# Two layers of graph attention: the second layer's groups taken two by two, with a ring of six

**Profile.** How to read it: one execution, slowest core, us unless ns; L and a number is a source line. 1 busy time by engine, 2 the same in 40 slices (tenths; PEclk the granted TensorE clock), 3 DMA queues, 4 the chain that set the end, 5 groups by cost and what they waited for, 6 DMA issues and landing times.

```text
span 546.0 us, 18284 instructions; the slowest of 8 cores (541.2 to 546.0 us)
## 1 busy us (share of the span) xinstructions
PE 485.2 (89%) x7394; PEld 384.5 (70%) x7394; DVE 484.4 (89%) x602; ACT 418.2 (77%) x539; POOL 36.3 (7%) x46
## 2 busy tenths in 40 slices
PE   2899879999999997777498999999999999999991
PEld 2899879999999997667355656666565655666551
DVE  1675999999999997999679998799987999799996
ACT  2686779999999899998269766797668886566550
POOL 2000000000000000000010021100211003020200
PEclk9999999999999998897789999999999999999996
DMA  6979543001000230145404634036220420000002
GB/s 178 304 223 280 215 157 98 4 23 22 2 22 4 82 105 13 35 125 155 155 0 167 163 137 157 2 78 205 101 83 1 95 64 1 1 2 2 2 1 78
DMA packets 9570, 48.37 MB, mean 89 GB/s; under 512 B 1288, under 2 KB 2312, under 8 KB 6416
## 3 DMA queue, kind: packets, MB, share of 16 engines
q1 hardware_dynamic: 9488, 47.21, 28.2%
HBM read 37.75 MB, written 1.06 MB: 71 GB/s over the span
## 4 chain that ended last, share of the span: by engine, by line
PE 59%; DVE 18%; issue 13%; ACT 6%; DMA 2%; DVEq 1%; SPq 0%; POOLq 0%; POOL 0%; ACTq 0%
PE bank L591 13%; PE bank L704 8%; PE bank L617 8%; PE bank L722 8%; PE bank L624 6%; PE bank L697 5%; DVE mask_space L1266 5%; PE bank L708 4%; PE bank L726 4%; ACT mask_space L938 2%; DVE mask_space L1259 2%; DMA mask_space<-in_W 2%; DVE mask_space L1082 2%; DVE mask_space L1089 2%; DVE mask_space L1075 1%
## 5 line engine op out<-in xcount | busy, mean ns | idle before, releaser
L938 ACT ACTIVATE mask_space<-bank,shift 128x1024 f32<-128x1024 f32 x128 | 142.7, 1117 | 58.7 <-PE bank L708 44.5
L1266 DVE TENSOR_TENSOR mask_space<-mask_space 128x1024 f16<-128x1024 f32 x128 | 153.2, 1228 | 16.3 <-ACT mask_space L938 10.1
L861 ACT ACTIVATE mask_space<-src_space,dst_up 128x512 fp8e4<-128x512 f32 x224 | 141.2, 715 | 0.0
L624 PE MATMUL bank<-mask_space 128*128 128x65 f16 x1408 | 122.5, 200 | 6.4 <-issue 2.1
L617 PE MATMUL bank<-mask_space 128*128 128x130 f16 x1344 | 110.4, 222 | 11.5 <-DVE mask_space L1089 7.4
L722 PEld LDWEIGHTS bank<-x_hi_space,mask_space 128*128 128x128 bf16 x1024 | 91.5, 97 | 31.4 <-issue 20.2
L722 PE MATMUL bank<-x_hi_space,mask_space 128*128 128x129 f16 x1024 | 106.0, 220 | 8.5 <-DVE mask_space L1266 7.8
L726 PE MATMUL bank<-x_hi_space,mask_space 128*128 128x65 f16 x1024 | 102.6, 192 | 0.0
L726 PEld LDWEIGHTS bank<-x_hi_space,mask_space 128*128 128x128 f16 x1024 | 90.3, 98 | 11.4
L617 PEld LDWEIGHTS bank<-mask_space 128*128 128x128 fp8e4 x1344 | 85.8, 99 | 13.1 <-issue 13.0
L624 PEld LDWEIGHTS bank<-mask_space 128*128 128x128 fp8e4 x1408 | 89.7, 101 | 7.2 <-issue 7.2
(11 more groups left out here) (139 smaller groups left out, 544.9 us busy)
## 6 DMA issues: line engine op xcount, KB each, us to landing
mask_space<-in_xT SPq DMA_DIRECT2D x8, 1024.0 KB, 10.5
hp_space<-in_x2T SPq DMA_DIRECT2D x4, 2048.0 KB, 10.3
hp_space<-in_v SPq DMA_DIRECT2D x4, 2048.0 KB, 10.1
adj_space<-in_adjT SPq DMA_DIRECT2D x5, 1024.0 KB, 5.2
x_lo_space<-x_lo_space SPq DMA_DIRECT2D x16, 256.0 KB, 4.0
mask_space<-x_lo_space SPq DMA_DIRECT2D x16, 256.0 KB, 3.9
X<-in_adjT SPq DMA_DIRECT2D x3, 1024.0 KB, 7.3
src_space<-src_scratch SPq DMA_DIRECT2D x8, 256.0 KB, 4.5
```

The costliest lines, as they stand in the source:

```text
L624: last = nc.tensor.matmul(to[:, at : at + F1], rows, both[:, o, :], start=(first and o == 0), stop=(m == UNITS - 1), skip_group_check=True,)
L861: last = act.activation(steps[:, n % STEPS, t * IB : (t + 1) * IB], src_bc[:, h % 2, :], ACT.Relu, bias=dst_up[:, jt, h : h + 1], scale=ST ...
L938: act.activation(E[:, G % RING, :], psS[G % 2], ACT.Exp, bias=shift[:, h : h + 1], scale=SCALE).then_inc(e_ready, 1)
L1266: nc.vector.tensor_tensor(plo[:, G % RING, :], E[:, G % RING, :], Ehi[:, G % RING, :], ALU.subtract).then_inc(plo_done, 1)
```

**Starting point.**

| | before |
|---|---|
| median of 3 runs | 548.84 us (548.76 to 549.91) |
| the profiled execution's own time | 548.16 us |
| its span, slowest core (core 6) | 546.0 us |
| spans of the eight cores | 541.2 to 546.0 us |
| busy, share of the span | PE 89%, DVE 89%, ACT 77%, POOL 7% |
| first exponent of the second layer starts | 277.87 us |
| last one ends | 531.60 us |
| exponents (ScalarE, line 938) | 128, 1117 ns each |
| low halves (VectorE, line 1266) | 128, 1228 ns each |
| products with the edges (VectorE, line 1259) | 39, 1277 ns each |

**Reference program.**

```python
# layer 0: 8 heads of 64, GAT with a 0/1 adjacency
hp  = einsum('nd,hdf->hnf', x, W)
e   = leaky_relu(hp @ a_src [:, :, None] + hp @ a_dst [:, None, :], 0.2)
att = softmax(where(adj > 0, e, -9e15), axis=-1)
x   = layernorm(x + elu(concat_heads(att @ hp)))
# layer 1: 8 heads of 64, masked attention; q = x, k = x2, v given
scores = where(adj > 0, (q * 64**-0.5) @ k.T, -9e15)
x   = layernorm(x + concat_heads(softmax(scores) @ v))
```

**Change tried.** The ring has six buffers. TensorE makes the scores of two groups in one step, first the high products of both, then the low products of both, and then weighs two groups, later by one group than before. ScalarE takes two exponents in a row, and then at most one other instruction (a few steps have two). The outputs of a head are copied two groups later, and the work for the next two heads is spread otherwise: squares of keys first, then the high halves of keys, then values, whose last piece goes into the next 32 groups. The last key and value pieces of VectorE move accordingly.

```diff
-    RING = 4
+    RING = 6
...
-        KEY_LOW_AT, VALUE_LOW_AT = (5, 7, 9, 11), (13, 15, 17, 21)
+        KEY_LOW_AT, VALUE_LOW_AT = (16, 19, 20, 22), (26, 28, 31)
...
-                def scores(G):
+                def high_scores(G):
...
                     need(pe, e_ready, G - 1)
...
+                def low_scores(G):
...
+                def scores(G):
+
+                    for J in (G, G + 1):
+                        high_scores(J)
+                    for J in (G, G + 1):
+                        low_scores(J)
...
                 scores(0)
-                scores(1)
-                for G in range(AG + 1):
+                for G in range(0, AG + 2, 2):
                     if G + 2 < AG:
                         scores(G + 2)
-                    if G > 0:
+                    if G:
+                        weigh(G - 2)
                         weigh(G - 1)
-                    c, s = G // (2 * GROUPS) + 1, G % (2 * GROUPS)
...
+                    for J in (G, G + 1):
+                        c, s = J // (2 * GROUPS) + 1, J % (2 * GROUPS)
...
-                        if s in (5, 7, 9, 11):
-                            key_norms(c, (s - 5) // 2)
...
+                            if s in (6, 8, 10, 12):
+                                key_norms(c, (s - 6) // 2)
...
                 def key_square(c, i):
+                    act.wait_ge(k_in, c * 16 + 16)
...
-                for G in range(AG + 1):
-                    if G < AG:
-                        exponent(G)
-                    if G == 2:
-                        square_others()
-                    c, s = G // (2 * GROUPS) + 1, G % (2 * GROUPS)
-                    if G > 0 and G % GROUPS == 1:
-                        if G > GROUPS:
-                            outputs(G // GROUPS - 1)
-                    if s == 10 and G < AG:
-                        query_copy(2 * c - 1)
-                    if c < PAIRS:
-                        if s in (2, 4, 6, 8):
-                            key_high(c, (s - 2) // 2)
-                        if s in (3, 5, 7, 9):
-                            key_square(c, (s - 3) // 2)
-                        if s in (12, 14, 16, 18):
-                            value_high(c, (s - 12) // 2)
-                        if s == 19:
-                            query_high(c)
-                        if s == 26:
-                            query_copy(2 * c)
+                for G in range(0, AG, 2):
+                    exponent(G)
+                    exponent(G + 1)
+                    for J in (G, G + 1):
+                        c, s = J // (2 * GROUPS) + 1, J % (2 * GROUPS)
+                        if J == 2:
+                            square_others()
+                        if J > GROUPS and J % GROUPS == 3:
+                            outputs(J // GROUPS - 1)
+                        if s == 12:
+                            query_copy(2 * c - 1)
+                        if c > 1 and s == 0:
+                            value_high(c - 1, 3)
+                        if c < PAIRS:
+                            if s in (4, 6, 8, 10):
+                                key_square(c, (s - 4) // 2)
+                            if s in (14, 16, 18, 20):
+                                key_high(c, (s - 14) // 2)
+                            if s in (24, 26, 30):
+                                value_high(c, (24, 26, 30).index(s))
+                            if s == 22:
+                                query_high(c)
+                            if s == 28:
+                                query_copy(2 * c)
...
-                    if G > GROUPS and G % GROUPS == 3:
+                    if G > GROUPS and G % GROUPS == 5:
...
+                    if c > 1 and s == 2:
+                        value_low(c - 1, 3)
```

More of the change, by code:

```diff
@@ L679, in turn_key_norms_back @@
                     nc.tensor.transpose(psM[0][:, P : P + 2], row_bc[0:2, :], ident[0:2, 0:2]).then_inc(km_turned, 1)
-                def scores(G):
+                def high_scores(G):
                     h, g = G // GROUPS, G % GROUPS
-                    keys = kT[h // 2 % 2][:, h % 2, :]
                     if g == 0:
@@ L687, in scores @@
                     need(pe, e_ready, G - 1)
+                    for k in range(2):
+                        jt = g + k * GROUPS
+                        rows = slice(k * F, (k + 1) * F)
+                        nc.tensor.matmul(
+                            psS[G % 2][:, k * IB : (k + 1) * IB], kT[h // 2 % 2][rows, h % 2, jt * P : (jt + 1) * P], qT[rows, h % 2, k, :],
+                            start=True, stop=False,
+                        )
+                def low_scores(G):
+                    h, g = G // GROUPS, G % GROUPS
                     if G in (0, 2):
@@ L695, in scores @@
                         jt = g + k * GROUPS
[L696 to L702, removed]
                         dst = psS[G % 2][:, k * IB : (k + 1) * IB]
                         last = nc.tensor.matmul(
-                            dst, keys[:, jt * P : (jt + 1) * P], qT[:, h % 2, 1 - k, :], start=False, stop=not mask_on_pe(G)
+                            dst, kT[h // 2 % 2][:, h % 2, jt * P : (jt + 1) * P], qT[:, h % 2, 1 - k, :], start=False, stop=not mask_on_pe(G)
                         )
@@ L792, in _ @@
                 scores(0)
-                scores(1)
-                for G in range(AG + 1):
+                for G in range(0, AG + 2, 2):
                     if G + 2 < AG:
                         scores(G + 2)
-                    if G > 0:
+                    if G:
+                        weigh(G - 2)
                         weigh(G - 1)
-                    c, s = G // (2 * GROUPS) + 1, G % (2 * GROUPS)
[L800 to L805, removed]
-                    if c < PAIRS:
-                        if s in (5, 7, 9, 11):
-                            key_norms(c, (s - 5) // 2)
[L809 to L814, removed]
+                    for J in (G, G + 1):
+                        c, s = J // (2 * GROUPS) + 1, J % (2 * GROUPS)
+                        if J == 4:
+                            turn_norms(1)
+                        if J == 6:
+                            turn_norms_back(1)
+                        if s == 8 and G < AG:
+                            turn_queries(2 * c - 1)
+                        if c < PAIRS:
+                            if s in (6, 8, 10, 12):
+                                key_norms(c, (s - 6) // 2)
+                            if s == 16:
+                                turn_key_norms(c)
+                            if s == 18:
+                                turn_key_norms_back(c)
+                            if s == 24:
+                                turn_queries(2 * c)
             @block.scalar
@@ L1430, in _ @@
                         largest_norms(1)
-                    if G == 4:
+                    if G == 6:
                         norms_over_rows(1)
-                    if G == 6:
+                    if G == 8:
                         norms_in_place(1)
+                    if c > 1 and s == 2:
+                        value_low(c - 1, 3)
                     if c < PAIRS:
@@ L1437, in _ @@
                             key_low(c, KEY_LOW_AT.index(s))
-                        if s == 13:
+                        if s == 15:
                             key_max(c)
@@ L1441, in _ @@
                             value_low(c, VALUE_LOW_AT.index(s))
-                        if s == 22:
+                        if s == 24:
                             query_low(c)
-                        if s == 16:
+                        if s == 18:
                             key_norms_over_rows(c)
-                        if s == 18:
+                        if s == 21:
                             key_norms_in_place(c)
```

**Effect.** New time over old: 0.9952, so close to no change.

The kernel after takes 546.39 us (median of 4 runs, 545.70 to 546.84) against 548.80 us before (548.37 to 549.91): a ratio of 0.9952, 95% interval 0.9934 to 0.9970. It is faster by 2.4 us, and the interval leaves out 1. Ratios and intervals here are of the fast executions alone, those in which no die ran at a lowered clock, while each median given beside them is of all executions, so that two medians need not divide exactly to the ratio. The prediction was 541.0 us (535.5 to 547.5): the time lies in the range, but the gain is less than a third of the 7.8 us forecast.

The account below looks back on a forecast made before the run. TensorE was taken to set the pace between disturbances, with a ScalarE loop of 3.72 us per pair and VectorE limiting the rest. From 548.80 us, 8 + 2 us were subtracted and 2 given back: 541.0 us, range 535.5 to 547.5.

Parts of the forecast that it names:

- The pace between disturbances: Second layer's undisturbed groups: TensorE sets the pace; four groups go from 7.53 us to about 7.47 us.
- some 0.05 us: Signalling term in the loop through ScalarE, which was put at 3.72 us per two groups.
- steady sequences gain under 1%: Undisturbed groups in the second layer: pairing saves TensorE switches once per two groups, yet gains under 1%.
- The change of head: ScalarE waits 1.62 us before the output copy, costing some 1.2 us at seven heads; copying two groups later removes 8 us.
- The bunching on VectorE: Key and value work in each second half of a head pair, about 33 us against 30, mostly absorbed by the ring.
- other disturbances: Second layer, disturbances besides the head changes: 2 us subtracted, not itemised further.
- 2 us given back: Added back to the forecast time after subtracting 8 + 2 us, charged for VectorE's bunched work.

**Why the prediction was wrong: the gain at the changes of head came, and the moved work on VectorE took much of it back.**

The change takes the second layer's groups in pairs with a ring of six buffers, copies each head's sums two exponents later, and moves the preparation of the next heads to other places. It was forecast to take the kernel from 548.8 to 541.0 us; it takes 546.4 us (ratio 0.9952, 0.9934 to 0.9970). The time lies in the stated range (535.5 to 547.5 us) only because its upper end allowed for a gain of 1.3 us.

**Main cause.** The gain comes from the end of ScalarE's wait at each change of head, and more than half of it is lost because the moved work leaves VectorE behind when the last two heads begin. From the first exponent to the copy of the last sums the layer took 257.3 us before and 254.6 us after: 6.0 us less in the first six heads (194.2 to 188.2), 3.3 us more in the last two (63.1 to 66.5). With only the ring of six and the later copy on the kernel before, the work's old places and groups taken singly, it took 251.2 us and the kernel 540.8 us (ratio 0.9887): 188.5 us for the six heads and 62.8 us for the last two.

**The pace between disturbances: the sum had the right form and one term too small.** It said 3.74 us a pair of groups on average after, 3.76 before, so almost no gain. It is 3.78 us, in nearly every pair, set by the loop from low products through two exponents to the next high products. The step from the end of the second exponent to the product that it releases had been put at some 0.05 us, for which there was no row, and takes 0.14 us. What TensorE saves in switches between products of half and full height is only waiting time in that loop. The first full product starts 0.33 us after a half-height pair, where full products of as many columns start 0.22 us apart. The Trainium skill, TensorEngine Tiling (Array Packing), Key Properties, states that a change of tiling mode drains TensorE; the added 0.11 us fit with that.

**Pairing gains nothing in this arrangement.** This was the prediction's reading (steady sequences gain under 1%), and it held: with the groups taken singly, the ring, the later copy and the new places of the work kept, and a few small steps of TensorE placed so that they don't wait for VectorE, the kernel took 544.4 us (0.9945), 254.9 us for the layer against 254.6. What pairing would do over the whole kernel with the work at its old places stays open: the run that tried it (574.4 us) lost 24.7 us to a buffer of key squares.

**The change of head: the mechanism right, the size too high.** The prediction gave 8 us for it, about 1.2 us at each of seven heads. The wait of 1.62 us ahead of the copy is gone in the kernel after. On the kernel before, with a ring of six and the weighing one group later, the copy one exponent later left the wait at 1.62 us and the kernel at 547.2 us (1.0006), and the copy two exponents later removed it and took the layer from 257.4 to 251.2 us: 6.2 us, not 8. What counts is the distance from the last weighing to the copy. Whether the ring of four would have had room for it was not run.

**The bunching on VectorE: the step that failed.** The prediction had it that "the ring of six should mostly absorb" about 33 us of work bunched in each second half of 32 groups, and charged 2 us, as much as it credited to other disturbances. In the runs the new places of the work cost 3.7 us: with the groups taken singly the layer took 254.9 us with them and 251.2 us with the old ones. The ring lets VectorE fall behind for a time. In the first six heads it catches up in the lighter halves, and there the new places even gave 0.9 us (188.5 to 187.6). In the last two it has as much to do as the pace allows, a pair there taking it 3.67 us of the 3.78, and cannot catch up: it comes to group 97's product 4.1 us behind the exponent's start (1.2 us before the change) and gets one more value piece of about 1.1 us that used to be done earlier. The 2.85 us by which it is further behind and 1.0 us of longer way to its last low half, less 0.5 us by which the exponents follow each other more closely, are the 3.3 us of the last two heads.

**It is the places and not the pairing.** In the last two heads the new places took 66.5 us in pairs and 67.3 us singly, the old places 62.3 us in pairs and 62.8 us singly. The slower pace of pairs there (3.78 us, where one masked and one unmasked group had taken 3.54 to 3.67 us) therefore costs nothing at the end.

**That VectorE sets the end was shown, not only argued.** With 7 of its products with the edges in the last two heads given to TensorE's masks and nothing else changed, the kernel took 540.3 us (0.9876), the layer 250.7 us, 4.0 us less than after, all of it in the last two heads (66.5 to 62.5), though TensorE got 14 more products. And on the two cores of the kernel after whose clock was lowered to 0.81 for most of these heads, the last exponent came 2.6 us later after the first than on the others, but VectorE's last low half came within 0.1 us of where it came on the others (253.5 us after the first exponent against 253.4).

**Why the sum missed by 5 us.** Forecast were 8 us for the change of head, 2 us for other disturbances and 2 us given back, 8 us in all. In the runs the ring with the later copy gave 6.1 us (257.3 to 251.2), the new places took 3.7 us (to 254.9) and the pairing with the small steps' places gave 0.2 us (to 254.6). That is 2.7 us, and the kernel became 2.4 us faster. The forecast counted the exponents, which are 6.5 us ahead of the kernel before at group 97, and should have counted VectorE, which is 3.7 us ahead there and 2.7 us at its last low half.

**What to carry to other kernels.**

A deeper ring lets the consumer fall behind, it doesn't do its work. Where an engine that is nearly full is the last to finish, follow its own progress, not that of the engine ahead of it, and move no work towards the end. Look at a wait that returns at each head as a distance between two steps in program order, and move one of them alone: moved together they leave it as it was. Before two groups are tied into one step, add up the loop of waits that this closes; here it came to as much as the engine time that it saved.

**What the runs showed of the hardware.**

- GpSimd and VectorE are slower side by side here. Core 3 of the kernel after, GpSimd's timeline and then VectorE's:

```profile
480.39 1.56 POOL L422 TENSOR_TENSOR gat<-gat,rd 128x256 f32<-128x256 f32 x1 [7.34 <-DVE rd L1439]
482.17 1.44 POOL L425 TENSOR_TENSOR X<-X,gat 128x256 f32<-128x256 f32 x1 [0.23 <-POOL gat L422]
```

```profile
478.86 1.22 DVE L1272 SCALAR_TENSOR_TENSOR mask_space<-mask_space,adjT 128x1024 f32<-128x1024 f32 x1
480.00 0.17 DVE L1439 RECIPROCAL rd<-sum_space 128x4 f32<-128x4 f32 x1
480.25 2.78 DVE L1279 TENSOR_TENSOR mask_space<-mask_space 128x1024 f16<-128x1024 f32 x2
482.95 1.75 DVE L1272 SCALAR_TENSOR_TENSOR mask_space<-mask_space,adjT 128x1024 f32<-128x1024 f32 x1
```

  The product with the edges takes 1.75 us beside GpSimd's addition and 1.22 us alone, the two low halves 2.78 us in place of 2.36. GpSimd's multiplication (line 422) takes 1.56 us beside two low halves; in the kernel before, core 6, it took 0.61 us where a low half overlapped it for only 0.2 us. The Trainium skill, SBUF — State Buffer, SBUF: two separate sides, states that the two engines share a pair of ports under an exclusive lock, also for a VectorE instruction with two inputs in SBUF; the added 0.53 us of the product fit with that, as GpSimd's addition had 0.66 us to go when it began. After the change more low halves meet GpSimd: 31 of the 128 on core 4, 1.42 us on average, against 19 on core 6 before, 1.28 us; alone they take 1.22 us in both. The mean of all 128 went from 1228 to 1269 ns.

- Late in the profiled execution of the kernel after, the clock of two cores was lowered. Core 4, windows as above:

```profile
475.00:482.00 7.00, 5.94 (x71) 3.56 (x69) 6.78 (x7) 3.44 (x4) 0.00 (x0) 1.00 0.00 0
490.00:500.00 10.00, 10.00 (x99) 5.98 (x98) 9.48 (x10) 5.38 (x6) 0.00 (x0) 0.81 0.01 2
```

  The granted clock went from 1.00 (2.4 GHz) to 0.81, between the two levels of 2.4 and 1.2 GHz, after a stretch in which TensorE had been busy 5.94 of 7 us. The Trainium skill, TensorE: Matmul & The Clock Gate, Part 1, names a clock of 13/16 for a whole die. The 0.81 agrees with that figure; that the whole die takes part does not hold here, as cores 6 and 7 of the same die stayed at 1.00. From the first exponent to the last copy the lower clock cost cores 4 and 5 0.7 us (255.4 against 254.6), nearly all of it behind VectorE's last low half, though their last exponents came 2.6 us later.
